# Masked target attention over item keys: the key products move from GpSimd and VectorE to VectorE alone, and the first targets move to the front of the key queue

### Which function is being tuned?

```python
# target_key [2048, 64], item_keys and item_values [2048, 200, 64], mask [2048, 200]; all fp32 but the mask
q = target_key @ W_target.T
k = einsum('bld,ed->ble', item_keys, W_item)
v = einsum('bld,ed->ble', item_values, W_value)
scores = einsum('bd,bld->bl', q, k) / 8
scores = scores + -1e8 * (1.0 - mask)
w = softmax(scores, axis=1)
y = einsum('bl,bld->bd', w, v)
```

### What does the change do?

The product over all 100 items of a chunk is made by VectorE in one instruction that reads the query straight from its PSUM bank. GpSimd's key products go, and with them the copy of the query that ScalarE made for it and the semaphores between them; GpSimd only spreads weights. The transfer of the first four rounds' targets moves from ScalarE's queue to the head of the queue that loads keys and values, ahead of the first keys.

```diff
--- before.py
+++ after.py
@@ -23,8 +23,6 @@
     TB = P // PARTS
     LI = L // PARTS
 
-    PI = 30
-
     COLS = 4
     KEY_BUFS = 2
     SPREAD_BUFS = 2
@@ -62,7 +60,6 @@
         key_sb = [sb(f"key{b}", [P, L, D]) for b in range(KEY_BUFS)]
         value_sb = [sb(f"value{t}", [P, LI * D]) for t in range(RT)]
         mask_raw = sb("mask_raw", [P, ROUNDS, L], int32)
-        query_sb = sb("query_sb", [P, D])
         dots = sb("dots", [P, L])
         scores = sb("scores", [P, L])
         shift = sb("shift", [P, 1])
@@ -120,8 +117,8 @@
         folded_copied, wv_copied, target_copied = (
             sem("folded_copied"), sem("wv_copied"), sem("target_copied"))
         mask_cast, mixed_clear = sem("mask_cast"), sem("mixed_clear")
-        target_staged, query_ready, query_copied = sem("target_staged"), sem("query_ready"), sem("query_copied")
-        multiplied, first_multiplied, summed = sem("multiplied"), sem("first_multiplied"), sem("summed")
+        target_staged, query_ready = sem("target_staged"), sem("query_ready")
+        multiplied, summed = sem("multiplied"), sem("summed")
         masked, shift_ready = sem("masked"), sem("shift_ready")
         exps_ready, placed = sem("exps_ready"), sem("placed")
         spread_ready = [sem(f"spread_ready{t}") for t in range(RT)]
@@ -173,6 +170,8 @@
                 load_values(r + 1, 0, False)
                 load_values(r + 1, 1, False)
 
+
+            sp.dma_start(target_sb[:, 0:HEAD, :], target_v[:, 0:HEAD, :]).then_inc(target_in, 16)
             load_key_chunks(0, 0, free=False)
             sp.dma_start(mask_raw[:, :, :], mask_v).then_inc(mask_in, 16)
             sp.dma_start(wv_sb, w_value).then_inc(wv_in, 16)
@@ -219,25 +218,6 @@
                                     base=0, pattern=[[-1, P]], channel_multiplier=1).then_inc(ident_ready, 1)
             nc.gpsimd.memset(exps_sb[:, :, :, :], 0.0).then_inc(exps_clear, 1)
 
-            def multiply(r, b, c):
-                pool.wait_ge(query_copied, r + 1)
-                items = key_sb[b][:, c * CI:c * CI + PI, :]
-                nc.gpsimd.tensor_tensor(items, items, query_sb[:, :].unsqueeze(1).to_broadcast([P, PI, D]),
-                                        ALU.mult).then_inc(first_multiplied, 1)
-
-            def whole(r, b, nth):
-
-                pool.wait_ge(keys_in[b], 16 * nth)
-                for c in range(CHUNKS):
-                    multiply(r, b, c)
-
-            def chunks(r, b, nth, parted):
-
-                pool.wait_ge(first_keys_in[b], 16 * parted)
-                multiply(r, b, 0)
-                pool.wait_ge(keys_in[b], 16 * nth)
-                multiply(r, b, 1)
-
             def spread_weights(r, first=False):
 
                 pool.wait_ge(weights_ready, r + 2)
@@ -249,19 +229,10 @@
                         spread[:, t % SPREAD_BUFS, :, :], weights[:, t, :].unsqueeze(2).to_broadcast([P, LI, TB]),
                         own[:, :].unsqueeze(1).to_broadcast([P, LI, TB]), ALU.mult).then_inc(spread_ready[t], 1)
 
-            chunks(0, 0, 1, 1)
             pool.wait_ge(own_ready, 1)
-            whole(1, 1, 1)
             spread_weights(0, first=True)
-            with pool.Fori(1, ROUNDS // 2 - 1) as h:
-                whole(2 * h, 0, h + 1)
-                spread_weights(2 * h - 1)
-                whole(2 * h + 1, 1, h + 1)
-                spread_weights(2 * h)
-            chunks(ROUNDS - 2, 0, ROUNDS // 2, 2)
-            spread_weights(ROUNDS - 3)
-            chunks(ROUNDS - 1, 1, ROUNDS // 2, 1)
-            spread_weights(ROUNDS - 2)
+            with pool.Fori(1, ROUNDS - 1) as r:
+                spread_weights(r)
 
 
         @block.vector
@@ -292,13 +263,11 @@
             def chunk(r, b, c):
                 n = CHUNKS * r + c
                 i0, i1 = c * CI, (c + 1) * CI
-
-                dve.wait_ge(query_copied, r + 1)
-                nc.vector.tensor_tensor(key_sb[b][:, i0 + PI:i1, :], key_sb[b][:, i0 + PI:i1, :],
-                                        query[:, 0:D].unsqueeze(1).to_broadcast([P, CI - PI, D]),
+                dve.wait_ge(query_ready, r + 1)
+                nc.vector.tensor_tensor(key_sb[b][:, i0:i1, :], key_sb[b][:, i0:i1, :],
+                                        query[:, 0:D].unsqueeze(1).to_broadcast([P, CI, D]),
                                         ALU.mult).then_inc(multiplied, 1)
                 dve.wait_ge(multiplied, n + 1)
-                dve.wait_ge(first_multiplied, n + 1)
                 nc.vector.tensor_reduce(out=dots[:, i0:i1], in_=key_sb[b][:, i0:i1, :],
                                         axis=AX.X, op=ALU.add).then_inc(summed, 1)
 
@@ -358,7 +327,6 @@
         def _(act):
             act.dma_start(wt_sb, w_target.rearrange("(p x) d -> p x d", x=WR)).then_inc(weights_in, 16)
             act.dma_start(wi_sb, w_item.rearrange("(p x) d -> p x d", x=WR)).then_inc(weights_in, 16)
-            act.dma_start(target_sb[:, 0:HEAD, :], target_v[:, 0:HEAD, :]).then_inc(target_in, 16)
 
             def copy_target(n):
                 r0, r1 = max(TURNS[n][0], DIRECT), TURNS[n][1]
@@ -372,12 +340,6 @@
                 if not first:
                     act.wait_ge(query_ready, r)
                 nc.scalar.copy(target_r[:, :], cols).then_inc(target_staged, 1)
-
-            def copy_query(r, first):
-                act.wait_ge(query_ready, r + 1)
-                if not first:
-                    act.wait_ge(first_multiplied, CHUNKS * r)
-                nc.scalar.copy(query_sb[:, :], query[:, 0:D]).then_inc(query_copied, 1)
 
             def cast_mask(r, raw, first):
                 if not first:
@@ -435,8 +397,6 @@
                 if left == 2:
                     stage_target(r + 2, target_t[:, bass.ds((r + 2 - DIRECT) * P, P)], False)
                 evacuate(r, 0, first)
-                if left == 2:
-                    copy_query(r + 2, False)
                 if left:
                     exps(r + 1, False)
                 evacuate(r, 1, first)
@@ -453,7 +413,6 @@
             nc.scalar.copy(w_query[:, :], mixed_ps[0:D, 0:D]).then_inc(folded_copied, 1)
             act.wait_ge(turned_target, 1)
             stage_target(0, turn[0][0:D, 0:P], True)
-            copy_query(0, True)
             act.wait_ge(turned_target, 2)
             stage_target(1, turn[1][0:D, 0:P], False)
             for n in range(1, len(TURNS)):
@@ -464,7 +423,6 @@
             cast_mask(0, raw_mask(0), True)
             act.wait_ge(turned_wv, 1)
             nc.scalar.copy(wv_t[:, :], out_ps[0:D, 0:D]).then_inc(wv_copied, 1)
-            copy_query(1, False)
             act.wait_ge(exps_clear, 1)
             exps(0, True)
             copy_weights(0, True)
```

### What did one profiled run look like?

How to read it: one execution, slowest core, us unless ns; L and a number is a source line. 1 busy time by engine, 2 the same in 40 slices (tenths; PEclk the granted TensorE clock), 3 DMA queues, 4 the chain that set the end, 5 groups by cost and what they waited for, 6 DMA issues and landing times.

```text
span 503.9 us, 15308 instructions
## 1 busy us (share of the span) xinstructions
PE 223.5 (44%) x6759; PEld 194.9 (39%) x6759; DVE 392.7 (78%) x129; ACT 79.9 (16%) x295; POOL 308.6 (61%) x99
## 2 busy tenths in 40 slices
PE   0212564453535525454354434525254263541667
PEld 0111553452525415443353434415253153441556
DVE  1699999694976949689495995949769499959832
ACT  1012021212020121210212012120201212130120
POOL 1608597583946739387492965839468396666710
PEclk9999998587875868668595675957658585695898
DMA  8999999999999999999999999999999999999995
GB/s 344 433 439 455 387 425 461 398 462 398 451 435 401 466 394 457 412 420 467 391 456 404 430 471 390 457 404 446 455 387 457 405 438 424 425 434 424 426 427 214
DMA packets 15127, 212.54 MB, mean 422 GB/s; under 512 B 3824, under 2 KB 3984, under 8 KB 4496
## 3 DMA queue, kind: packets, MB, share of 16 engines
q1 hardware_dynamic: 12608, 211.77, 98.4%
q10 hardware_dynamic: 2512, 0.69, 0.6%
HBM read 211.93 MB, written 0.52 MB: 422 GB/s over the span
## 4 chain that ended last, share of the span: by engine, by line
DMA 60%; DVE 18%; issue 10%; POOL 8%; PE 3%; ACT 0%; ACTq 0%; SPq 0%; POOLq 0%; DVEq 0%
DMA key<-in_r_item_keys 43%; DMA value<-in_r_item_values 14%; DVE dots L302 10%; DVE key L297 8%; POOL key L225 7%; DMA value<-in_r_target_key 3%; PE cross L545 2%; POOL spread L248 1%; PE placed_ps L530 1%; PE query L499 0%; PE mixed_ps L554 0%; PE out_ps L561 0%; ACT out_sb L425 0%; ACT target_r L374 0%; ACTq L360 0%
## 5 line engine op out<-in xcount | busy, mean ns | idle before, releaser
L297 DVE TENSOR_TENSOR key<-key,query 128x4480 f32<-128x4480 f32 x32 | 154.1, 4816 | 88.4 <-DMA key<-in_r_item_keys 74.2
L302 DVE TENSOR_REDUCE dots<-key 128x100 f32<-128x6400 f32 x32 | 218.2, 6820 | 1.1
L225 POOL TENSOR_TENSOR key<-key,query_sb 128x1920 f32<-128x1920 f32 x32 | 135.9, 4267 | 127.2 <-DMA key<-in_r_item_keys 111.9
L248 POOL TENSOR_TENSOR spread<-weights,own 128x1600 f32<-128x1600 f32 x60 | 171.9, 2885 | 44.3 <-PE cross L545 44.3
L545 PE MATMUL cross<-value,spread 128*32 128x64 f32 x6400 | 137.4, 255 | 105.8 <-issue 75.7
L545 PEld LDWEIGHTS cross<-value,spread 128*32 128x32 f32 x6400 | 125.8, 133 | 118.0 <-issue 114.5
L530 PE MATMUL placed_ps<-exps_sb,place 128*128 128x200 f32 x136 | 48.4, 532 | 101.3 <-ACT exps_sb L395 101.3
L530 PEld LDWEIGHTS placed_ps<-exps_sb,place 128*128 128x128 f32 x136 | 40.0, 313 | 103.5 <-ACT exps_sb L395 93.7
L395 ACT ACTIVATE exps_sb<-scores,shift 32x200 f32<-32x200 f32 x64 | 29.4, 459 | 100.9 <-DVE recip L290 92.9
L413 ACT COPY crossed<-cross 128x64 f32<-128x64 f32 x64 | 13.6, 212 | 152.0 <-PE cross L545 150.0
L499 PE MATMUL query<-w_query,target_r 64*128 64x64 f32 x36 | 8.6, 324 | 49.0 <-DVE key L297 38.8
(11 more groups left out here) (33 smaller groups left out, 40.0 us busy)
## 6 DMA issues: line engine op xcount, KB each, us to landing
value<-in_r_item_values SPq DMA_DIRECT2D x63, 1600.0 KB, 27.3
key<-in_r_item_keys SPq DMA_DIRECT2D x13, 6400.0 KB, 37.6
key<-in_r_item_keys SPq DMA_DIRECT2D x6, 3200.0 KB, 34.0
mask_raw<-in_r_mask SPq DMA_DIRECT2D x1, 1600.0 KB, 21.5
value<-in_r_item_values SPq DMA_DIRECT2D x1, 768.0 KB, 11.6
out<-out_sb ACTq DMA_DIRECT2D x16, 32.0 KB, 16.7
value<-in_r_item_values SPq DMA_DIRECT2D x1, 512.0 KB, 12.3
value<-in_r_target_key SPq DMA_DIRECT2D x1, 384.0 KB, 21.3
```

The lines of the kernel that those rows point to most:

```text
L225: nc.gpsimd.tensor_tensor(items, items, query_sb[:, :].unsqueeze(1).to_broadcast([P, PI, D]), ALU.mult).then_inc(first_multiplied, 1)
L248: nc.gpsimd.tensor_tensor(spread[:, t % SPREAD_BUFS, :, :], weights[:, t, :].unsqueeze(2).to_broadcast([P, LI, TB]), own[:, :].unsqueeze(1 ...
L297: nc.vector.tensor_tensor(key_sb[b][:, i0 + PI:i1, :], key_sb[b][:, i0 + PI:i1, :], query[:, 0:D].unsqueeze(1).to_broadcast([P, CI - PI, D ...
L302: nc.vector.tensor_reduce(out=dots[:, i0:i1], in_=key_sb[b][:, i0:i1, :], axis=AX.X, op=ALU.add).then_inc(summed, 1)
```

### What were the times without the change?

| what | value |
|---|---|
| time, median of 3 runs | 505.64 us (505.5 to 505.86) |
| the profiled execution: time, span | 505.7 us, 503.9 us |
| HBM read | 211.93 MB, 422 GB/s over the span |
| busy: DVE, POOL, PE | 392.7 us (78%), 308.6 us (61%), 223.5 us (44%) |
| DVE product over 4480 elements (L297), x32 | mean 4816 ns |
| DVE sum over 6400 elements (L302), x32 | mean 6820 ns |
| POOL product over 1920 elements (L225), x32 | 135.9 us, mean 4267 ns |
| DVE spread over 1600 elements (L353), x4 | mean 1821 ns |
| idle of DVE before its products | 88.4 us, 74.2 for keys, 14.2 for the first query |
| whole key load (6400 KB), issue to landing | median 37.6 us |
| chain that ended last | DMA 60%, DVE 18%, issue 10%, POOL 8%, PE 3% |

### Faster or slower?

The kernel now needs 0.59% more time.

The changed kernel takes 508.53 us (median of 6 runs, 508.27 to 509.68) against 505.76 us before (median of 6): a ratio of 1.0059, 95% interval 1.0048 to 1.0070. It is slower by 2.8 us.

What follows compares the result with a forecast made beforehand. Transfers at 430 GB/s were taken to bound the steady rounds, with no such slack for VectorE in the tail. 505.7 + 3.4 (shift left) + 1.1 (clock) = 510.2 us, range 507.3 to 512.6.

Steps and rivals of the forecast that it cites:

- The middle costs nothing: Steady rounds: VectorE's round grows from 24.1 to 28.1 us, still under the transfers' 30.57, so no time is lost.
- The product's new length: VectorE's key product, lengthened from 4480 to 6400 elements: 4.82 us becomes 6.8 us.
- VectorE's end: Tail: three rounds of 28.1 us from 399.6 end at 484.0 us instead of 477.3, a shift of 6.7 us.
- What the tail absorbs: TensorE's last placing and six cross groups: waits of 1.60 and 1.75 us absorb some of the shift, leaving 3.4 us.
- TensorE's clock: Ahead of the last placing TensorE idles about 8 us, so its clock probably falls: 1.1 us charged.
- The earlier first query is worth nothing: Start of the kernel: about 5 us of VectorE's wait saved, but no transfer ends sooner for it.
- The other side: Transfers a third of a per cent or more faster without GpSimd's key products: 504.0 us; faster by over 0.2% given 0.07.

### Why was the prediction right, and where its size was off?

The main cause of the measured 2.8 us: VectorE's rounds grew from 24.1 to 28.1 us, and in the last three rounds nothing hides that. With VectorE alone in the last three rounds of the old kernel, and nothing else changed, the kernel took 508.92 us (ratio 1.0064, 1.0047 to 1.0081). With GpSimd's products put back in just those rounds of the new scheme it took 505.67 us (ratio 1.0002, 0.9992 to 1.0012).

**The middle costs nothing (right).** It was argued that a round of 28.1 us still fits into the 30.57 us that the transfers take. The middle window has the same length and the same 430 GB/s in both kernels, VectorE's busy time in it went from 23.98 to 27.97 us, and the keys of round 13 start VectorE at 399.62 and 399.69 us. The later request for keys came out of queueing time: issue to landing fell from 37.6 to 33.6 us.

**The product's new length (right).** 6.8 us was forecast by scaling; 6815 ns was measured.

**VectorE's end (right).** Forecast 484.0 us; its last maximum starts at 483.64 and takes 0.36 us. Forecast shift 6.7 us; the placing of the last weights on TensorE started 6.77 us later (486.52 against 479.75). It has two parts: the last round starts 2.8 us late (455.98 against 453.19, when its keys had landed) and is itself 4.0 us longer. So slack ahead of the last round would have saved only the first part: with two rounds on VectorE alone in the old kernel, the last round started on time (453.21) and the placing still came 4.0 us late.

**What the tail absorbs (the step that missed: the term was too small).** The prediction let two waits of TensorE for values, 3.35 us together, vanish behind that placing, and left 3.4 us of the shift. In fact 5.5 us could vanish. From the start of the placing to the start of the kernel's last matmuls it was 21.44 us before (479.75 to 501.19) and 17.39 after (486.52 to 503.91). Of these 17.39 us, 1.41 are the lower clock (next paragraph), so the same work without waits takes 16.0 us. Two more kernels give the same: 18.41 us with VectorE alone in the last three rounds of the old kernel, of which 2.42 are matmuls that ran longer than at the full clock, and 17.94 us with it alone in the last two, of which 1.95 are; both leave 16.0. So 21.4 - 16.0, about 5.5 us, stood against the 3.35. What the prediction lacked is mainly a third wait of 0.75 us and about 1.5 us of slower matmuls: in the old kernel's profiled execution the second placing took 2.74 us instead of 1.62 and the cross group ahead of it 1.97 instead of 1.65. With two rounds on VectorE alone the placing started 4.0 us late and the kernel lost 0.8 us (ratio 1.0018); the third such round added 2.53 us of lateness and 2.50 us of time by the medians (3.0 between the profiled executions).

**TensorE's clock (right, a little small).** A charge of 1.1 us was made for a clock that falls while TensorE idles ahead of the placing. After 7.79 us of idling the placing took 3.03 us instead of 1.62, so 1.41 more, at a granted clock of 0.56 in the window from 485 to 490 us, so mostly its lower level, 1.2 GHz. In the kernels with three and two rounds on VectorE alone the cross group behind the placing was slow too, and the clock cost 2.4 and 2.0 us. With both terms as measured the sum is 505.7 + 6.8 - 5.5 + 1.4 = 508.4 us, against 508.41 us for the profiled execution; the sizes are read from this same execution, so the agreement only shows that no other term is needed. The forecast of 510.2 us was 1.8 us too high: 2.1 us too little absorbed, less 0.3 us too little charged for the clock.

The old kernel's tail does not pay for its clock in this way. With only the target transfer moved, the placing ahead of the same work took 3.04 us and the second one 1.62, at a granted clock of 1.00 from 490 to 495 us where the old kernel's profiled execution had 0.79, and it took 505.46 us in that execution against 505.7. A slow placing is hidden there, because the last value load closes the kernel or nearly does: its pieces landed at 497.3, 498.5 and 499.3 us in both, TensorE waited 0.3 us for one of them in the kernel with the target move, and came 0.4 us behind the last of them in the old kernel's profiled execution. So the slower second placing is a trait of that one execution, and no run shows that work packed without waits brings the clock up.

**The last value load (not in the prediction).** It is asked for 7.3 us later, since its buffer comes free by work behind the late placing, but the transfers have run out of other work by then: its last piece landed 7.9 us after its issue instead of 12.4, at 502.2 us instead of 499.3. Its readers on TensorE started at 502.4. So this load alone would have held the end to within 0.2 us of where it came, and a landing half a microsecond later would have cost time that the prediction has no term for. That it did not is luck as far as the prediction goes.

**The earlier first query is worth nothing (right).** It was put at about 5 us of waiting saved on VectorE. With the first targets' transfer moved and nothing else changed, VectorE's first product went from 17.41 to 11.25 us, 6.2 us sooner, and the time was 505.59 us (ratio 0.9999, 0.9990 to 1.0009). The transfers were busy all along.

**The other side (did not happen).** The way to "no slower" was a faster stream of transfers once GpSimd's products no longer share the memory. The stream kept its 430 GB/s. The Trainium skill (SBUF — State Buffer, section "Who interferes with whom") says that transfers and compute engines don't contend there, and that a VectorE instruction with one SBUF input outside its two-port modes does not contend with GpSimd. The traces agree: the transfers moved 430 GB/s in a middle round with GpSimd busy for 19.9 of 30.6 us and with 11.5; the old products, one operand of which lies in PSUM, took 4809 to 4822 ns over all 32, beside a GpSimd that was 61% busy; the new ones took 6800 to 6823 ns.

### What carries over to other kernels?

An engine that is idle for want of data in the steady state is not free in the tail: count its rounds from the moment when its last input but two lands, and compare with the landing of the last one; here two rounds of 28.1 us from 399.7 end at 455.9, behind the 453.2 at which the last keys are there, and the last round's own 4.0 us come on top. Work can be shared between engines differently in the last rounds than in the loop; here thirteen rounds of VectorE alone cost nothing that could be measured and three cost 0.6%. When a delayed chain of work is to absorb lateness in its waits, do not add up the largest waits: take its whole length in the old kernel less its length without any wait (21.4 and 16.0 us here), then charge the clock. And follow the loads that this chain releases, since they can close the kernel as well.

### What did the runs show of the hardware?

Writing out two rounds of TensorE's code behind its loop, with a small change of order in one kernel and without one placing in the other, made the kernel 6 us slower (508.53 to 514.71 and 514.45 us), while the instruction queue carried 10 packets instead of 3. TensorE stood still inside groups of equal matmuls, for 1.0, 2.05, 2.36 and 1.86 us in one kernel and for 0.7, 0.7, 4.1 and 1.2 us in the other. These gaps follow the place in the code and not the data: in the first kernel they lie 127 matmuls apart, counted over all of TensorE's matmuls (30 into one group, then 55, 80 and 95 into later ones), and in the other 127 or twice that, but for one matmul. With a weight load to each, 127 matmuls are 254 instructions. In six of the eight the DMA engines were busy with data; during the gap of 1.86 us their share was 0.15 and during that of 1.2 us 0.00, so busy transfers are not needed for a gap. The Trainium skill (Runtime: NRT & Kernel Launch, section "Instruction fetch mechanics") says that each engine fetches its instructions by a DMA queue of its own in blocks of 16 KiB, or 256 instructions; 10 packets with 0.16 MB and the distance of the gaps agree with that. That the gaps are waits for such blocks is inferred from these facts together; no run here separated them.
